# First attention: later weights held until the key weight is in, first products reordered, absolute sums of weights moved three to four loop steps later

## The chip, the cores and the metric

One Trainium2 chip, all 8 cores of it. Every core runs the same program on its own slice of the tokens. The metric is the device time of one execution in microseconds, that of the slowest core.

## The reference

Four layers over x [4, 256, 256] with a context of the same shape, each added to x behind a layer norm:

```python
x = x + L0_xattn(layernorm(x), ctx, ctx, mask, w_q, w_k, w_v, w_o, b_o)
x = x + L0_ffn(layernorm(x), w1, w2, w3)
x = x + L1_xattn(layernorm(x), ctx, ...)
x = x + L1_ffn(layernorm(x), ...)
```

The change lies in the first layer, and in the weights' absolute means that the second one needs:

```python
# L0_xattn: 32 heads of 8 values in 8 groups that share keys and values
q = (Q @ w_q.T).reshape(B, S, G, HG, HD)
k = (K @ w_k.T).reshape(B, S, G, HD)
v = (V @ w_v.T).reshape(B, S, G, HD)
scores = einsum('bnghd,bmgd->bnghm', q, k) / sqrt(HD)   # -inf at padding and above the diagonal
out = einsum('bnghm,bmgd->bnghd', softmax(scores), v).reshape(B, S, D)
return out @ w_o.T + b_o
# L0_ffn: every weight is rounded to -1, 0 or 1 times its mean absolute value
scale = 1.0 / clip(mean(abs(w)), 1e-5, None)
```

## The kernel before, in words

The program is one function per layer: `first_attention`, `first_ffn`, `second_attention` and the last one. Inside each there is one instruction stream per engine, written out by hand in a block; the streams meet only in semaphores, and each engine and each DMA queue works strictly in its written order. So the order of the work around the change is the order of the lines.

**Loads.** SP issues x, wk, wv, the two masks, then the large weights one behind the other (WVC, WKC, w12, w3, WK, WV, WQ, tables, WO, WA, WG). ScalarE issues the context CT, wq, cols (scales and biases per row), wo and bo on its own queue. GpSimd issues tri (the causal mask) and mask1. wk and wv count on the same semaphore, `s_wk`. On core 6 wk is issued at 1.22 us, wv at 1.72, w3 at 6.80.

**Prologue.** TensorE runs warm-up products (`keep_warm`, L85) and then waits for CT and for both wk and wv (`s_wk` at 32). It makes the keys of all groups (L521, 64 rows), transposes the normalised x (L527), and goes on to the stacking products. Keys and queries are split into three bf16 terms each, and small selection products stack the terms of a group along the rows, so that one bf16 product later has the accuracy of f32. For the keys VectorE makes the terms: masks (L423, L424), then L427, L429, L431 behind ScalarE's first copy (L357). TensorE stacks two pairs of key groups (`stack_keys`, L533), six products for a pair; VectorE brings them out of PSUM into Km (`keys(0)`, `keys(1)`, L436, two instructions each). Then come the query products (L564), their three terms (ScalarE L362, VectorE L445 to L449, once for each half of the heads), the value product (L568), whose result VectorE takes to Vaug (L454), and the first stacked queries (L539, ScalarE L372). GpSimd meanwhile fills selection matrices and identities, splits CT into two bf16 parts (L335, L337) and then, weight by weight as they land, the large weights (L842).

**Loop.** G0 + 2 = 10 steps over the 8 groups, with TensorE, ScalarE and VectorE each one or two steps apart. In step s TensorE makes three tiles of scores of group s (`maxima`, L581 to L586), of which VectorE takes the row maxima (L468); it makes the transposed scores of group s - 2 (`scores`, L606 to L613), which ScalarE exponentiates (L393); it stacks the next queries or keys (`stacks`, brought out by ScalarE, L372 to L375) and turns the maxima of group s - 1 (L597), which VectorE copies into Qt (L481). The products with the values follow in two halves (`products`, L622 and L624). Between these stand sums that only the second layer needs: ScalarE takes the absolute sums of w1 and w2 (L399, four instructions in steps 0 to 3), VectorE those of w3 (L489, two in steps 0 and 1). In step 8 one product (L660) adds them up.

Of the kernel before, what the change touches and what calls it, by code (L numbers as in the profile page):

```python
# [8 lines left out]
ALU = mybir.AluOpType  # L9
# [3 lines left out]
P = 128  # L13
S, D = 256, 256
TB = S // P
# [213 lines left out]
def first_attention(p):  # L229
# [13 lines left out]
    with ExitStack() as c:  # L243
# [20 lines left out]
        bank = [p.pair[i // 2][:, i % 2 * 512:(i % 2 + 1) * 512] for i in range(8)]  # L264
        (s_x, s_ct, s_wk, s_wq, s_wo, s_m, s_cols, s_eng, s_zero, s_pick, s_var, s_sd, s_xn, s_dch, s_tr, s_xT, s_v, s_va, s_k, s_khi, s_kp, s_q, s_qhi, s_qp,
         s_valid, s_st, s_sk, s_kk, s_aq, s_cts, s_a, s_fa, s_nt, s_mr, s_s, s_e, s_pv, s_ot, s_t, s_ao, s_aoT, s_aot, s_y, s_xr, s_tern, s_abs, s_warm, s_tot) = \
            p.sems(c, "x0 ct0 wk0 wq0 wo0 m0 cols0 eng0 zero0 pick0 var0 sd0 xn0 dch0 tr0 xT0 v0 va0 k0 khi0 kp0 q0 qhi0 qp0 "
                      "valid0 st0 sk0 kk0 aq0 cts0 a0 fa0 nt0 mr0 s0 e0 pv0 ot0 t0 ao0 aoT0 aot0 y0 xr0 tern0 abs0 warm0 tot0")
        p.spent = range(s_x.num, s_tot.num + 1)

        with nc.Block() as block:  # L271
            @block.sync
            def _(sp):
                sp.dma_start(p.X[:, :, :], a["x"].rearrange("(t p) d -> p t d", p=P)).then_inc(s_x, 16)
                sp.dma_start(wk[:, :, :], a["wk0T"].rearrange("(k p) n -> p k n", p=P)).then_inc(s_wk, 16)
                sp.dma_start(wv[:, :, :], a["wv0T"].rearrange("(k p) n -> p k n", p=P)).then_inc(s_wk, 16)
                sp.dma_start(mask_i[:, :], a["mask_tok"]).then_inc(s_m, 16)
                sp.dma_start(mask_r[KR:KR + 1, :], a["mask_row"]).then_inc(s_m, 16)
                load_weights(p, sp, "WVC WKC")
                sp.dma_start(p.w12, a["w12T"].rearrange("(k p) n -> p k n", p=P)).then_inc(p.loaded["w12"], 16)  # L280
                sp.dma_start(p.w3, a["w3T"].rearrange("(k p) n -> p k n", p=P)).then_inc(p.loaded["w3"], 16)
                load_weights(p, sp, "WK WV WQ")
                sp.dma_start(p.ropeK[:, :, :], a["ropeK"]).then_inc(p.loaded["rope"], 16)
                sp.dma_start(p.ropeQ[:, :, :], a["ropeQ"]).then_inc(p.loaded["rope"], 16)
                sp.dma_start(p.qkw[:, :], a["qkw"]).then_inc(p.loaded["qkw"], 16)
                sp.dma_start(p.sel[:, :, :], a["sel"]).then_inc(p.loaded["sel"], 16)
                sp.dma_start(p.confT[:, :, :], a["confT"].rearrange("(k p) e -> p k e", p=P)).then_inc(p.loaded["conf"], 16)
                sp.dma_start(p.confb[:, :], a["confb"]).then_inc(p.loaded["conf"], 16)
                sp.dma_start(p.wealth[:, :], a["wealth"]).then_inc(p.loaded["conf"], 16)
                load_weights(p, sp, "WO WA WG")  # L290

            @block.gpsimd
            def _(g):
# [39 lines left out]

                g.wait_ge(s_ct, 16)
                g.tensor_copy(p.CTS[:, 0, :, :], CT[:, :, :]).then_inc(s_cts, 1)  # L335
                g.wait_ge(s_cts, 1)
# [9 lines left out]
            def _(act):  # L346
                act.dma_start(CT[:, :, :], a["ctxT"].rearrange("(k p) n -> p k n", p=P)).then_inc(s_ct, 16)
                act.dma_start(wq[:, :, :], a["wq0T"].rearrange("(k p) n -> p k n", p=P)).then_inc(s_wq, 16)
                act.dma_start(cols[:, :], a["cols"]).then_inc(s_cols, 16)
                act.dma_start(wo[:, :, :], a["wo0T"].rearrange("(k p) n -> p k n", p=P)).then_inc(s_wo, 16)  # L350
                act.dma_start(bo[:, :], a["bo0"]).then_inc(s_wo, 16)
                act.wait_ge(s_eng, 3)
# [7 lines left out]
                for h in range(2):  # L360
                    act.wait_ge(s_q, h + 1)
                    act.activation(qp[:, 0, h, :], bank[3 - h][:, 0:S], ACT.Copy, scale=HD0 ** -0.5).then_inc(s_qhi, 1)  # L362
                act.wait_ge(s_cols, 16)
                done = 0

# [20 lines left out]
                for s in range(G0 + 2):  # L386
                    if s >= 2:
                        g = s - 2
                        if g >= SLOTS:
                            act.wait_ge(s_pv, 1)  # L390
                        for i in range(3):
                            act.wait_ge(s_s, 3 * g + i + 1)
                            act.activation(exps(g)[:, i, :], bank[i][:, :], ACT.Exp).then_inc(s_e, 1)  # L393
                    if s + 1 < len(JOBS):
                        stacked(s + 1)
                    if s < len(ABS):
                        m, k = ABS[s]
                        act.wait_ge(p.loaded["w12"], 16)
                        act.activation(p.W12[:, k, m * HID0:(m + 1) * HID0], p.w12[:, k, m * HID0:(m + 1) * HID0], ACT.Abs,  # L399
                                       accum_out=p.asum[:, m, k:k + 1]).then_inc(s_abs, 1)  # L400
                    if s == 6:
                        held(0)
# [8 lines left out]
            def _(v):  # L411
# [28 lines left out]
                keys(0)  # L440
                keys(1)

                for h in range(2):
# [39 lines left out]
                for g in range(G0):  # L483
                    maxima(g)
                    if g >= 1:
                        rows(g - 1)
                    if g < 2:
                        v.wait_ge(p.loaded["w3"], 16)
                        v.tensor_reduce(p.asum[:, 2, g:g + 1], p.w3[:, 3 * g:3 * g + 3, :], AX.XY, ALU.add, apply_absolute_value=True).then_inc(s_abs, 1)  # L489
                rows(G0 - 1)  # L490
# [24 lines left out]
            def _(pe):  # L515
                pe.wait_ge(s_warm, 1)
                keep_warm(p, pe, bank[7][:, :], 9)
                pe.wait_ge(s_ct, 16)
                pe.wait_ge(s_wk, 32)
                for k in range(KD):  # L520
# [24 lines left out]
                def stacks(step):  # L545
                    nonlocal jobs
                    for kind, i in JOBS[step]:
# [5 lines left out]
                        jobs += 1  # L553

                pe.wait_ge(s_pick, 2 * len(TERMS0) + 1)
                pe.wait_ge(s_kp, 3)
                pe.wait_ge(s_valid, 4)
                for b in range(2):
                    stack_keys(b, bank[4 + b], s_sk)
                pe.wait_ge(s_wq, 16)  # L560
                pe.wait_ge(s_xT, 1)
                for h in range(2):
                    for k in range(KD):
                        mm = pe.matmul(bank[3 - h][:, 0:S], wq[:, k, h * P:(h + 1) * P], xT[:, k, :], start=(k == 0), stop=(k == KD - 1))  # L564
                    mm.then_inc(s_q, 1)
                for t in range(TB):
                    for k in range(KD):
                        mm = pe.matmul(bank[0][:, t * KR:(t + 1) * KR], CT[:, k, t * P:(t + 1) * P], wv[:, k, :], start=(k == 0), stop=(k == KD - 1))  # L568
                mm.then_inc(s_v, 1)
                pe.wait_ge(s_qp, 3)  # L570
# [64 lines left out]

                pe.wait_ge(s_kk, 2 * 2)
                pe.wait_ge(s_va, 1)
                for s in range(G0 + 2):
                    if s < G0:
                        pe.wait_ge(s_aq, (1, 2, 3, 5, 6, 8, 9, 10)[s])  # L640
                        maxima(s, (0, 1))
# [1152 lines left out]
```

## Time and profile before

| | us |
|---|---|
| median of 3 runs (lowest, highest) | 207.63 (207.59, 208.06) |
| the profiled execution | 207.99 |
| its span on the slowest core (core 6) | 206.2 |
| spans of the eight cores | 203.0 to 206.2 |

The span is the time from the first to the last instruction of a core. The engines' busy times in that span are TensorE 183.4, VectorE 139.4, ScalarE 95.8 and GpSimd 94.6 us. The first attention takes about the first 70 us, the second layer ends near 89, the third near 157.

### The profile page before, as it was taken

How to read it: one execution, taken by the hardware profiler on the slowest of the kernel's cores; microseconds unless marked ns; L12 is line 12 of the kernel's file. 1: busy time of each engine (PE TensorE's matmuls, PEld its weight loads, DVE VectorE, ACT ScalarE, POOL GpSimd, SP SyncE). 2: the span in 40 equal slices, each digit the busy share in tenths (PEclk: the TensorE clock that was granted, in tenths of full speed). 3: DMA queues.
4: the chain of work that ended last, by engine and by line, in shares of the span. 5: the costliest groups of instructions: out<-in, count | busy, mean ns of one | idle time of the engine just before them, and what ended most of it. 6: DMA issues, size and time to landing. Idle time of an engine off the chain costs nothing.

```text
span 206.2 us, 3895 instructions; the slowest of 8 cores (203.0 to 206.2 us)
## 1 busy us (share of the span) xinstructions
PE 183.4 (89%) x1521; PEld 133.0 (64%) x1521; DVE 139.4 (68%) x316; ACT 95.8 (46%) x197; POOL 94.6 (46%) x111
## 2 busy tenths in 40 slices
PE   7069889999799799969899988999999999999994
PEld 2038665764546474529785566677876997888872
DVE  6356589685597569855998657858465761856673
ACT  2010349985634563523438567564637464322320
POOL 8996338999200000034068999999990000000000
PEclk9855899999999999999999999999999999999999
DMA  5999999990000000019999200000000000000000
GB/s 152 228 307 337 316 271 332 312 298 34 2 3 0 0 0 0 3 51 279 295 307 343 80 0 0 3 0 0 3 2 0 3 3 0 3 0 2 3 0 25
DMA packets 11608, 20.61 MB, mean 100 GB/s; under 512 B 1732, under 2 KB 7494, under 8 KB 11334
## 3 DMA queue, kind: packets, MB, share of 16 engines
q1 hardware_dynamic: 10374, 19.48, 30.5%
q10 hardware_dynamic: 928, 0.79, 1.5%
q0 software_dynamic: 288, 0.10, 0.4%
q8 instruction: 12, 0.20, 0.4%
q14 instruction: 6, 0.05, 0.1%
HBM read 20.33 MB, written 0.13 MB: 99 GB/s over the span
## 4 chain that ended last, share of the span: by engine, by line
PE 38%; DVE 9%; ACT 7%; issue 2%; DVEq 0%
PE d L1664 9%; PE d L1679 4%; PE c L1283 3%; ACT E L1032 3%; PE c L1315 3%; PE c L1258 2%; PE d L1613 2%; DVE ropeT L1129 2%; PE d L1599 1%; PE c L1270 1%; PE d L85 1%; ACT ropeT L1040 1%; PE d L1673 1%; PE c L1237 1%; PE c L1302 1%
## 5 line engine op out<-in xcount | busy, mean ns | idle before, releaser
L842 POOL TENSOR_TENSOR kv_room<-kv_room 128x512 bf16<-128x512 f32 x6 | 6.5, 1118 | 30.5 <-DVE xn L109 20.4
L468 DVE TENSOR_REDUCE NM<-pair 128x2 bf16<-128x512 f32 (+1 forms) x24 | 15.8, 688 | 5.9 <-PE pair L583 3.8
L1664 PE MATMUL d<-zm,WB 128*128 128x256 bf16 x168 | 19.3, 273 | 0.0
L1664 PEld LDWEIGHTS d<-zm,WB 128*128 128x128 bf16 x168 | 16.3, 98 | 1.9
L1032 ACT ACTIVATE E<-c,bias,rq 128x512 f32<-128x512 f32 x16 | 12.3, 773 | 4.9 <-DVE bias L1120 4.9
L1129 DVE TENSOR_TENSOR ropeT<-c,ropeT 128x512 bf16<-128x512 f32 x16 | 10.7, 685 | 5.6 <-ACT ropeT L1040 5.6
L842 POOL TENSOR_TENSOR WB<-WB 128x448 bf16<-128x448 f32 x16 | 14.3, 937 | 0.0
L1040 ACT ACTIVATE ropeT<-c 128x512 bf16<-128x512 f32 x16 | 9.2, 598 | 9.4 <-PE c L1270 9.4
L1258 PE MATMUL c<-kv_room,QT 128*128 128x512 bf16 x48 | 13.0, 388 | 0.1
L85 PE MATMUL pair<-warm 128*128 128x512 bf16 x36 | 10.8, 443 | 1.3 <-POOL warm L294 1.3
L79 ACT ACT_TABLE_LOAD x8 | 10.3, 1283 | 3.4 <-issue 3.3
L1283 PE MATMUL c<-kv_room,ropeT 128*128 128x128 bf16 x144 | 10.1, 219 | 1.2 <-DVE ropeT L1129 1.2
L1283 PEld LDWEIGHTS c<-kv_room,ropeT 128*128 128x128 bf16 x144 | 8.9, 96 | 2.8 <-DVE ropeT L1129 1.8
L1115 DVE TENSOR_REDUCE nm<-c 128x1 f32<-128x512 f32 x16 | 10.5, 682 | 0.1
L1679 PE MATMUL d<-WQ,WDA 128*128 128x256 bf16 x84 | 10.3, 273 | 0.0
L1270 PE MATMUL c<-identf,E 128*128 128x128 f32 x64 | 9.1, 273 | 0.0
L393 ACT ACTIVATE kv_room<-pair 128x512 f32<-128x512 f32 x15 | 8.0, 619 | 2.5 <-PE pair L607 2.5
L1679 PEld LDWEIGHTS d<-WQ,WDA 128*128 128x128 bf16 x84 | 8.1, 98 | 1.3 <-DVE WQ L1556 0.2
L842 POOL TENSOR_TENSOR WQ<-WQ 128x4096 bf16<-128x4096 f32 x1 | 7.0, 7017 | 4.1 <-DMA WQ<-WQ_in 4.1
L481 DVE CAST Qt<-pair 2x512 bf16<-2x512 f32 x8 | 5.6, 697 | 3.9 <-PE pair L597 3.8
L372 ACT ACTIVATE Qt<-pair,cols 99x512 bf16<-99x512 f32 x8 | 5.6, 708 | 5.4 <-PE pair L539 5.4
L716 POOL MEMSET less<- 128x1 f32 x1 | 0.1, 103 | 17.3 <-POOLq L271 17.3
(310 smaller groups left out, 486.5 us busy)
## 6 DMA issues: line engine op xcount, KB each, us to landing
WB<-WB_in SPq DMA_DIRECT2D x1, 3584.0 KB, 16.3
WQ<-WQ_in SPq DMA_DIRECT2D x1, 2048.0 KB, 15.9
WO<-WO_in SPq DMA_DIRECT2D x1, 2048.0 KB, 19.8
WG<-WG_in SPq DMA_DIRECT2D x1, 1792.0 KB, 15.4
WDA<-WDA_in SPq DMA_DIRECT2D x1, 1792.0 KB, 25.3
raw<-w12T_in SPq DMA_DIRECT2D x1, 1408.0 KB, 14.3
WA<-WA_in SPq DMA_DIRECT2D x1, 1024.0 KB, 22.6
WD<-WD_in SPq DMA_DIRECT2D x1, 896.0 KB, 20.0
```

Source lines behind the costliest of these rows:

```text
L85: pe.matmul(out, p.warm[:, 0:P], p.warm[:, :], start=True, stop=True)
L468: v.tensor_reduce(out, src, AX.X, ALU.max, negate=True).then_inc(s_fa, 1)
L842: return g.tensor_tensor(half(words, 1), words_f32(words), half(words, 0), ALU.subtract)
L1032: act.activation(E[:, u % 2, h, :], Sb(h)[:, :], ACT.Exp, bias=bias[:, u % 2, h:h + 1], scale=rq[:, 1, REP1 * u + h:REP1 * u + h + 1], acc ...
L1040: act.activation(PTs[:, i % 4, 0, :], turned(u, k)[:, :], ACT.Copy).then_inc(s_phi, 1)
L1115: ch.add(v.tensor_reduce(nm[:, u % 2, h:h + 1], Sb(h)[:, :], AX.X, ALU.max, negate=True))
L1129: v.tensor_tensor(PTs[:, i % 4, 1, :], turned(u, k)[:, :], PTs[:, i % 4, 0, :], ALU.subtract).then_inc(s_plo, 1)
L1258: pe.matmul(Sb(h)[:, :], half(QT[:, REP1 * u + h, :, :], x), half(p.KT[:, u, :, :], y), start=(i == 0), stop=False)
L1270: mm = pe.transpose(turned(u, k)[:, h * P:(h + 1) * P], E[:, u % 2, h, k * P:(k + 1) * P], p.identf[:, :])
L1283: mm = pe.matmul(bank[6][:, h * P:(h + 1) * P], PTs[:, i % 4, x, h * P:(h + 1) * P], half(p.V[:, k, u * HD1:(u + 1) * HD1, :], y), start=( ...
L1664: mm = pe.matmul(lora(m, w), half(p.WB[:, w, t, m * P:(m + 1) * P, :], x), zm[:, y, w, t, :], start=(i == 0), stop=(i == 3 * ET1 - 1))
L1679: mm = pe.matmul(ranks(t), half(p.WDA[:, m, t * P:(t + 1) * P, :], x), HW[:, y, m, :], start=(m == 0 and i == 0), stop=(m == MT1 - 1 and i ...
```

## The change

- SP issues x, wq and the masks, then waits until wk is in (`s_wk` at 16), and only then issues the large weights. wo and bo go from ScalarE's queue to SP's, behind WV.
- ScalarE's queue carries CT, wk, cols and wv; wv has a semaphore of its own (`s_wv`).
- GpSimd waits for the sixth query term (`s_qp` at 6) before it splits CT.
- TensorE runs 15 warm-up products in place of 9, waits for CT and wk alone ahead of the key product, then after the transposes waits for wv and makes the value product, stacks the first pair of key groups, makes the query products, and stacks the second pair behind them.
- The second pair of key groups is brought into Km by ScalarE (scale and bias as in the later pairs), no longer by VectorE.
- TensorE's waits ahead of the loop are split: Km before step 0, Vaug only before step 2.
- ScalarE's four absolute sums run in steps 3 to 6, VectorE's two in steps 4 and 5.

```diff
             def _(sp):
                 sp.dma_start(p.X[:, :, :], a["x"].rearrange("(t p) d -> p t d", p=P)).then_inc(s_x, 16)
-                sp.dma_start(wk[:, :, :], a["wk0T"].rearrange("(k p) n -> p k n", p=P)).then_inc(s_wk, 16)
-                sp.dma_start(wv[:, :, :], a["wv0T"].rearrange("(k p) n -> p k n", p=P)).then_inc(s_wk, 16)
+                sp.dma_start(wq[:, :, :], a["wq0T"].rearrange("(k p) n -> p k n", p=P)).then_inc(s_wq, 16)
+                sp.dma_start(mask_r[KR:KR + 1, :], a["mask_row"]).then_inc(s_m, 16)
                 sp.dma_start(mask_i[:, :], a["mask_tok"]).then_inc(s_m, 16)
-                sp.dma_start(mask_r[KR:KR + 1, :], a["mask_row"]).then_inc(s_m, 16)
+                sp.wait_ge(s_wk, 16)
                 load_weights(p, sp, "WVC WKC")
...
-                load_weights(p, sp, "WK WV WQ")
+                load_weights(p, sp, "WK WV")
+                sp.dma_start(wo[:, :, :], a["wo0T"].rearrange("(k p) n -> p k n", p=P)).then_inc(s_wo, 16)
+                sp.dma_start(bo[:, :], a["bo0"]).then_inc(s_wo, 16)
+                load_weights(p, sp, "WQ")
...
                 g.wait_ge(s_ct, 16)
+                g.wait_ge(s_qp, 6)
                 g.tensor_copy(p.CTS[:, 0, :, :], CT[:, :, :]).then_inc(s_cts, 1)
...
                 act.dma_start(CT[:, :, :], a["ctxT"].rearrange("(k p) n -> p k n", p=P)).then_inc(s_ct, 16)
-                act.dma_start(wq[:, :, :], a["wq0T"].rearrange("(k p) n -> p k n", p=P)).then_inc(s_wq, 16)
+                act.dma_start(wk[:, :, :], a["wk0T"].rearrange("(k p) n -> p k n", p=P)).then_inc(s_wk, 16)
                 act.dma_start(cols[:, :], a["cols"]).then_inc(s_cols, 16)
-                act.dma_start(wo[:, :, :], a["wo0T"].rearrange("(k p) n -> p k n", p=P)).then_inc(s_wo, 16)
-                act.dma_start(bo[:, :], a["bo0"]).then_inc(s_wo, 16)
+                act.dma_start(wv[:, :, :], a["wv0T"].rearrange("(k p) n -> p k n", p=P)).then_inc(s_wv, 16)
...
                 act.wait_ge(s_cols, 16)
+                act.wait_ge(s_sk, 2)
+                for e in range(2):
+                    act.activation(Km[:, e, 2:4, :], bank[5][0:ROWS, :].rearrange("p (g n) -> p g n", g=2), ACT.Identity,
+                                   scale=cols[:, e:e + 1], bias=cols[:, 2 + e:3 + e]).then_inc(s_ka, 1)
...
-                    if s < len(ABS):
-                        m, k = ABS[s]
+                    if 3 <= s < 3 + len(ABS):
+                        m, k = ABS[s - 3]
...
                 keys(0)
-                keys(1)
-
...
-                    if g < 2:
+                    if 4 <= g < 6:
                         v.wait_ge(p.loaded["w3"], 16)
-                        v.tensor_reduce(p.asum[:, 2, g:g + 1], p.w3[:, 3 * g:3 * g + 3, :], AX.XY, ALU.add, apply_absolute_value=True).then_inc(s_abs, 1)
+                        v.tensor_reduce(p.asum[:, 2, g - 4:g - 3], p.w3[:, 3 * (g - 4):3 * (g - 4) + 3, :], AX.XY, ALU.add, apply_absolute_value=True).then_inc(s_abs, 1)
...
-                keep_warm(p, pe, bank[7][:, :], 9)
+                keep_warm(p, pe, bank[7][:, :], 15)
                 pe.wait_ge(s_ct, 16)
-                pe.wait_ge(s_wk, 32)
+                pe.wait_ge(s_wk, 16)
...
+                pe.wait_ge(s_wv, 16)
+                for t in range(TB):
+                    for k in range(KD):
+                        mm = pe.matmul(bank[0][:, t * KR:(t + 1) * KR], CT[:, k, t * P:(t + 1) * P], wv[:, k, :], start=(k == 0), stop=(k == KD - 1))
+                mm.then_inc(s_v, 1)
...
-                for b in range(2):
-                    stack_keys(b, bank[4 + b], s_sk)
+                stack_keys(0, bank[4], s_sk)
...
-                for t in range(TB):
-                    for k in range(KD):
-                        mm = pe.matmul(bank[0][:, t * KR:(t + 1) * KR], CT[:, k, t * P:(t + 1) * P], wv[:, k, :], start=(k == 0), stop=(k == KD - 1))
-                mm.then_inc(s_v, 1)
+                stack_keys(1, bank[5], s_sk)
                 pe.wait_ge(s_qp, 3)
                 stacks(0)
...
-                pe.wait_ge(s_kk, 2 * 2)
-                pe.wait_ge(s_va, 1)
                 for s in range(G0 + 2):
+                    if s == 0:
+                        pe.wait_ge(s_kk, 2)
+                        pe.wait_ge(s_ka, 2)
+                    if s == 2:
+                        pe.wait_ge(s_va, 1)
```

## Rows read from the trace of the kernel before

**Rows 1.** Spans of the cores: us from first to last instruction

```profile
core 1: 204.8 us, clock 0.967
core 6: 206.2 us, clock 0.967
```

**Rows 2.** Waits of core 6, first 60 us: total us, times, longest

```profile
PE pair L521 <- DMA wv<-wv0T_in: 5.0, 1, 5.0
...
POOL WK L842 <- DMA WK<-WK_in: 5.1, 1, 5.1
...
ACT pick_words L383 <- PE pair L624: 2.5, 1, 2.5
```

**Rows 3.** DMA issues of core 6: KB, us from issue to landing

```profile
raw<-w3T_in SPq DMA_DIRECT2D x1, 768.0 KB, 15.2
...
wk<-wk0T_in SPq DMA_DIRECT2D x1, 64.0 KB, 4.5
wv<-wv0T_in SPq DMA_DIRECT2D x1, 64.0 KB, 8.5
```

**Rows 4.** Timeline, core 6, 0 to 25 us: start, us, instruction, [idle before]

```profile
1.30 4.02 PE L85 MATMUL pair<-warm 128*128 128x512 bf16 x9 [1.30 <-POOL warm L294]
...
10.33 1.94 PE L521 MATMUL pair<-CT,wk 128*64 128x256 f32 x4 [5.00 <-DMA wv<-wv0T_in]
...
15.23 2.77 PE L533 MATMUL pair<-kp,pick_words 65*99 65x256 bf16 x12 [1.92 <-issue]
...
17.79 3.62 PE L564 MATMUL pair<-xT,wq 128*128 128x256 f32 x8
...
21.20 1.70 PE L568 MATMUL pair<-wv,CT 128*128 128x64 f32 x8
...
23.66 1.28 ACT L372 ACTIVATE Qt<-pair,cols 99x512 bf16<-99x512 f32 x2 [1.83 <-PE pair L539]
...
24.50 0.38 PE L581 MATMUL pair<-tri,identb 128*128 128x512 bf16 x1 [0.28 <-ACT Qt L372]
```

**Rows 5.** Timeline, core 2, 7 to 18 us

```profile
7.93 1.13 DVE L109 TENSOR_SCALAR xn<-X,ln_mv,ln_rs 128x256 f32<-128x256 f32 x2
...
10.45 0.28 DVE L423 TENSOR_SCALAR kp<-mask_r 1x256 bf16<-1x256 int32 x1 [1.39 <-DMA mask_r<-mask_row_in]
...
12.57 0.42 DVE L427 TENSOR_TENSOR kr<-pair,kp 64x256 f32<-64x256 f32 x1 [1.63 <-ACT kp L357]
...
13.34 0.71 DVE L431 TENSOR_TENSOR kp<-kr,kp 64x256 bf16<-64x256 f32 x1
...
14.15 1.49 PE L533 MATMUL pair<-kp,pick_words 65*99 65x256 bf16 x12 [0.98 <-issue]
...
15.47 1.89 PE L564 MATMUL pair<-xT,wq 128*128 128x256 f32 x8
```

**Rows 6.** Timeline, core 1, loop start and second half of PV

```profile
21.58 0.38 PE L581 MATMUL pair<-tri,identb 128*128 128x512 bf16 x1 [0.28 <-ACT Qt L372]
...
56.71 1.07 PE L622 MATMUL pair<-PT,Vaug 128*32 128x512 f32 x2
```

**Rows 7.** Timeline, core 6, loop steps 1 to 7 and GpSimd's last split

```profile
30.47 0.78 ACT L374 ACTIVATE Km<-pair,cols 99x512 bf16<-99x512 f32 x1
...
31.43 0.95 DVE L489 TENSOR_REDUCE asum<-raw 128x1 f32<-128x768 f32 x1
...
31.81 0.79 ACT L399 ACTIVATE W<-raw 128x704 bf16<-128x704 f32 x1
...
33.15 0.10 PEld L585 LDWEIGHTS pair<-Km,Qt 99*128 99x128 bf16 x1 [0.72 <-DVE NM L468]
...
41.76 0.70 DVE L481 CAST Qt<-pair 2x512 bf16<-2x512 f32 x1 [0.19 <-PE pair L597]
...
44.15 0.69 DVE L468 TENSOR_REDUCE NM<-pair 128x2 bf16<-128x512 f32 x1 [0.37 <-PE pair L586]
...
45.02 0.70 DVE L481 CAST Qt<-pair 2x512 bf16<-2x512 f32 x1 [0.19 <-PE pair L597]
...
49.44 3.59 POOL L842 TENSOR_TENSOR WA<-WA 128x2048 bf16<-128x2048 f32 x1
```

More of the change, by code:

```diff
@@ L264, in first_attention @@
         bank = [p.pair[i // 2][:, i % 2 * 512:(i % 2 + 1) * 512] for i in range(8)]
[L265 to L268, printed above, removed]
+        (s_x, s_ct, s_wk, s_wv, s_wq, s_wo, s_m, s_cols, s_eng, s_zero, s_pick, s_var, s_sd, s_xn, s_dch, s_tr, s_xT, s_v, s_va, s_k, s_khi, s_kp, s_q, s_qhi, s_qp,
+         s_valid, s_st, s_sk, s_kk, s_ka, s_aq, s_cts, s_a, s_fa, s_nt, s_mr, s_s, s_e, s_pv, s_ot, s_t, s_ao, s_aoT, s_aot, s_y, s_xr, s_tern, s_abs, s_warm, s_tot) = \
+            p.sems(c, "x0 ct0 wk0 wv0 wq0 wo0 m0 cols0 eng0 zero0 pick0 var0 sd0 xn0 dch0 tr0 xT0 v0 va0 k0 khi0 kp0 q0 qhi0 qp0 "
+                      "valid0 st0 sk0 kk0 ka0 aq0 cts0 a0 fa0 nt0 mr0 s0 e0 pv0 ot0 t0 ao0 aoT0 aot0 y0 xr0 tern0 abs0 warm0 tot0")
         p.spent = range(s_x.num, s_tot.num + 1)
```

## The prediction

> **What bounds the kernel now.** The profiled execution took 207.99 us; its span is 206.2 us, on core 6 [rows 1], so 1.79 us lie around it. The median of the runs is 207.63, 0.36 below. The change touches only the first attention, so I read that stage first in the waits: the largest wait of TensorE ahead of the loop is for a transfer, 5.0 us for wv [rows 2]. The first product (L521) needs only ctx and wk, but its semaphore counts wk and wv together. The DMA view says why that costs: wk landed 4.5 us after its issue, wv 8.5 [rows 3], thus at 5.7 and 10.2 us.
>
> The timeline shows what hangs on it. The warm-up products end at 5.3, L521 starts at 10.33, and the loop over the groups (first L581) starts at 24.50 [rows 4]. I call that moment T0. The other cores run the same steps earlier: T0 is 21.58 on core 1 [rows 6]. What follows T0 is nearly fixed: 206.2 - 24.50 = 181.7 on core 6, and 204.8 - 21.58 = 183.2 on core 1. The 1.5 us more of core 1 are where the PV products of the second half begin: its first two L622 take 1.07 us [rows 6], about 0.6 on core 6; TensorE ran at the lower of its two levels there. Cores 4 and 7 show the same, so three cores of eight. Hence the form of the sum: span = the worst core's T0, plus 181.7 or 183.2, plus what the loop itself gains or loses.
>
> **The prologue after the change, on the worst kind of core.** Core 2 is such a core: its x lands late, and its normalised x is ready only at 7.93 + 1.13 = 9.06 [rows 5]. (Half of the cores have it this late, the others earlier.)
> - *TensorE's start.* wk now goes second on ACT's queue, at about 1.25 us instead of 1.22; it should land as before, at 5.7 on core 6 and within a microsecond of that on the others. Fifteen warm-up products replace nine. Nine took 4.02 us [rows 4], 0.43 each, so fifteen end between 6.6 (if the last six run at the higher level) and 7.7. L521 starts there, some 3 us earlier than now. At the higher level it needs 1 us and ends at 7.6, so on this core x is later than the keys. (All at the lower level it ends at 9.6; that belongs to the first rival.)
> - *Masks.* They wait today until 10.45 [rows 5]. They leave SP's queue ahead of the big loads, which are now held until wk is in. My estimate is 7 to 9, between wk's 5.7 and wv's 10.2, and thus under the cover of x. Bounds: at wk's landing, or at 10.45 as now; the latter adds 1.4 us to the sum.
> - *Key terms on VectorE*, behind x: the masks, L423's 0.28 and one smaller, 0.49 together; then L427's start to L431's end, 12.57 to 14.05, 1.48 [rows 5]. That is with GpSimd running beside it; the new wait puts GpSimd's split of ctx behind the sixth query term, but other GpSimd work stays, so I keep the number. Keys ready: 9.06 + 0.49 + 1.48 = 11.03.
> - *TensorE's chain*: six stacking products, eight query products, six stacking products. At the higher level, by starts on core 2: 15.47 - 14.15 = 1.32 for twelve stacking products, thus 0.66 for six; the eight queries by their 1.89 less 0.16 of drain, 1.73 [rows 5]. With 0.10 to start and 0.17 to drain: 11.03 + 0.10 + 0.66 + 1.73 + 0.66 + 0.17 = 14.35. The value product (1 to 1.7 us) now runs ahead of these, in the gap up to 11.1, if wv is in by then. That is its cover; without it, it costs itself in full.
> - *ScalarE* now makes the second pair of keys: from 30.47 to the next instruction at 31.81, and 0.1 to finish, 1.45 us [rows 7]; until 15.83 with 0.03 between. VectorE is relieved of it: it has one pair (some 1.5) behind 11.9 and three query terms (1.2), done by 14.8, so it does not set T0.
> - *Loop start*: from the first Qt (23.66) to L581 (24.50) 0.84 [rows 4]. T0 = 15.83 + 0.84 = 16.67.
>
> The same chain at the lower level: twelve stacking products 17.79 - 15.23 = 2.56, thus 1.28 for six; the queries 3.62 less 0.2 [rows 4]. 1.28 + 3.42 + 1.28 instead of 3.05 is 2.9 more: T0 = 19.6. On a core with early x the key product sets the start: 7.6, 0.4 for its copy on ScalarE, 1.48 for the terms, so keys at 9.5 and T0 = 15.1. I take 16.7: the warm-up reaches now up to the first product, and the broken stretch of TensorE is shorter than today.
>
> **The loop.** VectorE's two absolute sums of w3 (0.95 each, [rows 7]) leave steps 0 and 1 and come in steps 4 and 5. In step 1 TensorE waited 0.72 for VectorE right behind one of them (L585 at 33.15 [rows 7]), and in step 0 VectorE would start some 0.45 earlier: up to 1.2 gained. In steps 4 and 5 VectorE idles only 0.37 (ahead of L468 at 44.15 [rows 7]), so 0.95 costs 0.58, twice: 1.16 lost. Net 0, bounds -1.2 (hidden) and +1.2 (nothing gained early). ScalarE's four sums (0.79 each and a short read behind it [rows 7]) leave steps 0 to 3 for 3 to 6; step 3 keeps its price, the one in step 6 falls in the 2.5 us for which ScalarE waits on PV [rows 2], and the two between push the exponentials by 1 to 2 us, whose readers come later. Nothing. The point of both moves is that their loads are there: w3 landed at 22.0 (6.80 + 15.2, [rows 3]); held some 2.7 us longer that is 24.7, while step 0 would end at 19.3.
>
> **What else is moved.** The hold shifts SP's whole tail (WVC to WG) by about 2.7 us at the start, less later, as the DMA engines are full. GpSimd, moved behind the query terms, begins its splits at some 15; it waited 5.1 us for WK [rows 2], so both early splits fit before WK. wo goes from ACT's queue to SP's, behind WV, and is read only at the end of the stage. All at nothing; if GpSimd's cover were gone, the stage's end would have to wait for its last split, now at 53.0 (49.44 + 3.59 [rows 7]) while the second half's PV products stand at 56.71 and later [rows 6].
>
> **The landing of wv.** It landed 8.5 us after its issue, third on SP's queue and with the big loads right behind it [rows 3]; it now goes out fourth on ACT's, at about 2.5 us, before they are released. The nearest rows are wk's 4.5 and its own 8.5, so it lands between 7.0 and 11.0; I take 7.5 to 9, as nothing large is in flight until wk is in, and then the value product is covered. The Trainium skill (DMA: Bandwidth & Descriptors, section Queues, rings and completion order) says that a DMA engine takes turns between the queues that have work, packet by packet; by that rule a wv on another queue than the big loads alternates with them once they are out, and the sum would be that of the second rival. No row here shows that order.
>
> **Sum.** 16.7 + 183.2 + 0.1 = 200.0 us of span, 6.2 less than now: 207.99 - 6.2 = 201.8, and 0.36 lower for the median of the runs: **201.4 us**.
>
> **Rivals.**
> - *TensorE stays at its lower level through the query products* on the worst core. For: the twelve stacking products took 2.77 us on six of eight cores [rows 4] and 1.49 on two [rows 5]. Against: they stand today behind 5 us without a product. With 19.6 + 0.1 + 181.7 or 183.2 the span is 201.4 or 202.9, the time 202.8 or 204.3. Chance 0.25.
> - *wv lands late*: the released loads share the DMA engines with it, and TensorE's key stacking, which now stands behind the value product, waits. For: today it is the last of the first loads to land, 4.5 us behind wk. Against: it has no large load ahead of it. Landing at 10.2 as now, and 1.7 of value product at the lower level: stacking starts at 11.9 instead of 11.1, so 202.2; landing at 11.0, 203.0. Chance 0.12.
> - *x lands early*, since less is in flight: T0 = 15.1 with the masks in time: 196.9 or 198.4 of span, 198.3 or 199.8 in time. Chance 0.18.
> - *The gain is not there or turns*: the loop starts at the lower level and stays there. Of a step's 3.26 us (the Qt rows at 41.76 and 45.02) TensorE's chain is all but the 0.70 of the row copy [rows 7], and would nearly double: 2.5 more. It decides from three steps on. With four: 19.6 + 183.2 + 10 = 212.8 of span, 214.2. For: today the loop starts behind 6 us of unbroken products; then it will start behind gaps. Against: slower products fill the gaps themselves. Chance 0.05.
>
> **How the numbers follow.** The forecast has 0.40; its time stands as the predicted one. The range takes in the rivals but the last and the far ends: 198.8 to 204.3. A measurement of this kernel can tell about 0.3% (0.6 us) from no change. Slower by more than that: the last rival and a share for what I have not seen, 0.06; within it 0.02; faster 0.92.
>
> **What would show it.** L521 behind the warm-up at 6.6 to 7.7, without a wait for wv; L423 ahead of 9; L533 first at about 11; the first L581 between 15 and 17.5 on every core; steps 4 and 5 at 3.8 instead of 3.26. The forecast is wrong if the first L581 stays above 20, if TensorE waits for wv over 2 us, or if the stretch from the first L581 to the end grows beyond 184.

## The result, and the profile of the changed kernel

The changed kernel takes 209.22 us (median of 20 runs, 207.52 to 219.95), the kernel before beside it 207.62 (20 runs, 206.91 to 208.45). The ratio is 1.0067, with a 95% interval of 1.0042 to 1.0092: slower by 0.7%, where 201.4 us and faster was forecast. The profiled execution took 209.2 us. (A few executions of any kernel come out several per cent longer, often with one die slower than the other; the far highest values here and below are such, and the ratios leave them out.)

The loop starts 8 us earlier, as forecast, and all of it is lost again before the second layer. The cores' spans (us from first to last instruction) already say that it depends on the core; before they lay within 203.0 to 206.2:

```profile
core 3: 205.7 us, clock 0.983
core 4: 201.1 us, clock 0.992
...
core 6: 207.4 us, clock 0.984
core 7: 201.0 us, clock 0.992
```

The timeline of core 6 up to the loop (start, us, instruction, idle before it). Lines have moved: L526 was L521, L538 was L533, L573 was L564, L587 was L581, L369 is ScalarE's new part.

```profile
1.30 5.11 PE L85 MATMUL pair<-warm 128*128 128x512 bf16 x15 [1.30 <-POOL warm L297]
7.49 1.05 PE L526 MATMUL pair<-CT,wk 128*64 128x256 f32 x4 [1.07 <-DMA wk<-wk0T_in]
...
8.96 1.00 PE L563 MATMUL pair<-wv,CT 128*128 128x64 f32 x8
10.98 0.83 PE L538 MATMUL pair<-kp,pick_words 65*99 65x256 bf16 x6 [1.02 <-POOL pickw L327]
11.65 1.89 PE L573 MATMUL pair<-xT,wq 128*128 128x256 f32 x8
...
16.47 0.38 PE L587 MATMUL pair<-tri,identb 128*128 128x512 bf16 x1 [0.33 <-ACT Qt L379]
...
7.40 0.79 DVE L109 TENSOR_SCALAR xn<-X,ln_mv,ln_rs 128x256 f32<-128x256 f32 x2
8.22 0.30 DVE L430 TENSOR_SCALAR kp<-mask_r 1x256 bf16<-1x256 int32 x1
...
14.30 1.45 ACT L369 ACTIVATE Km<-pair,cols 99x512 bf16<-99x512 f32 x2 [0.34 <-PE pair L538]
```

Set beside [rows 4], the products are those of the same lines at about half the time: the key product 1.05 us for 1.94, the queries 1.89 for 3.62. TensorE waits 1.07 us for wk and not at all for wv. The loop starts at 16.47 instead of 24.50; on the other cores between 14.92 and 16.84.

What the hold does to the loads, in the view of the DMA issues (KB, us to landing) of core 6:

```profile
WO<-WO_in SPq DMA_DIRECT2D x1, 2048.0 KB, 21.0
...
wk<-wk0T_in ACTq DMA_DIRECT2D x1, 64.0 KB, 6.1
wv<-wv0T_in ACTq DMA_DIRECT2D x1, 64.0 KB, 5.4
```

wk is issued at 1.26 and lands at 7.4, later than before (5.7); wv, issued at 2.48, lands at 7.9 (10.2). SP gets to the first large weight at 7.37 instead of 3.13. WO lands at 46.9, before at 41.0.

The end of the stage on core 6, the large f32 split of WO and WA on GpSimd and then VectorE's rounding of the layer's weights (L501, L505; these were L496, L500):

```profile
46.92 7.02 POOL L851 TENSOR_TENSOR WO<-WO 128x4096 bf16<-128x4096 f32 x1 [1.50 <-DMA WO<-WO_in]
53.89 3.60 POOL L851 TENSOR_TENSOR WA<-WA 128x2048 bf16<-128x2048 f32 x1
...
49.38 0.29 DVE L481 TENSOR_TENSOR xn<-pair,rinv 128x128 f32<-128x128 f32 x1
49.59 0.15 DVE L500 TENSOR_REDUCE mean<-pair 128x3 f32<-128x6 f32 x1
49.78 4.18 DVE L501 TENSOR_SCALAR mean<-mean 128x3 f32<-128x3 f32 x1
...
54.20 5.83 DVE L505 TENSOR_SCALAR raw<-raw,inv 128x1408 f32<-128x1408 f32 x3
```

And the kernel before, same core, same work (L496, L500); its two splits ended at 49.48 and 53.03, ahead of both:

```profile
57.55 0.17 DVE L496 TENSOR_SCALAR mean<-mean 128x3 f32<-128x3 f32 x1
...
57.97 2.75 DVE L500 TENSOR_SCALAR raw<-raw,inv 128x1408 f32<-128x1408 f32 x3
```

An instruction on 128x3 values takes 4.18 us where it took 0.17: it ends at 53.96, and the split of WO at 53.94. The three scalings behind it take 5.83 instead of 2.75, beside the split of WA. The first of the three starts at 54.20 and ends only at 58.24, behind the end of WA's split at 57.49; the other two take their usual time. That is 4.0 + 3.1 = 7.1 us. VectorE's instructions that read PSUM (L481, L500) are not longer while the same split runs.

What hangs on VectorE (the second half's normalisation, L480 and L481, written behind the rounding) comes at 64.01 instead of 64.69, so 7.4 of the 8.0 us are gone. TensorE has nothing meanwhile. Timeline of core 6, and the stretches 54 to 63, 63 to 69 and 69 to 72 us (length, busy time of PE, PEld, DVE, ACT, POOL, granted clock of TensorE, DMA share, GB/s):

```profile
65.13 1.11 PE L684 MATMUL pair<-identf,xn 128*128 128x128 f32 x4 [7.06 <-DVE xn L481]
...
67.32 3.04 PE L690 MATMUL pair<-wo,wq 128*128 128x256 f32 x8
```

```profile
54.00:63.00 9.00, 4.08 (x34) 2.54 (x26) 8.90 (x8) 1.69 (x3) 3.50 (x1) 0.99 0.00 0
63.00:69.00 6.00, 3.65 (x10) 2.80 (x12) 2.01 (x7) 2.69 (x5) 0.00 (x0) 0.50 0.00 0
69.00:72.00 3.00, 1.75 (x7) 1.03 (x6) 1.95 (x6) 0.48 (x2) 0.10 (x1) 0.89 0.00 0
```

Behind 7 us without a product the granted clock is 0.50, the 1.2 GHz level (before: 1.00 in all three stretches), and the products with wo take 3.04 us instead of 1.99. From the normalisation to the start of the second layer it takes 71.57 - 64.01 = 7.56 us instead of 70.36 - 64.69 = 5.67, so the lower level costs 1.9 us in all. The second layer starts at 71.57 instead of 70.36; from there to the end both kernels take 135.8 us. On cores 0, 4 and 7 the split of WO starts 4.0 to 5.0 us earlier; the same meeting costs 2.7 to 4.5 us there, the products with wo take 1.99, and the spans are 201.0 to 201.5.

### The profile page after: what moved, and what is told of

Read it like the earlier page. It is cut to its first block, busy times and chain, and to the rows that moved or that the text cites. A ratio compares the mean times of both kernels' runs of the same rounds, so it can differ in the third digit from the quotient of the medians.

```text
span 207.4 us, 3898 instructions; the slowest of 8 cores (201.0 to 207.4 us)
## 1 busy us (share of the span) xinstructions
PE 180.7 (87%) x1517; PEld 131.4 (63%) x1527; DVE 144.1 (69%) x314; ACT 97.2 (47%) x199; POOL 94.8 (46%) x111
## 4 chain that ended last, share of the span: by engine, by line
PE 38%; DVE 9%; ACT 7%; issue 2%; DVEq 0%
PE d L1673 9%; PE d L1688 4%; PE c L1292 3%; ACT E L1041 3%; PE c L1324 3%; PE d L1622 2%; PE c L1267 2%; DVE ropeT L1138 2%; PE d L1608 1%; PE c L1279 1%; ACT ropeT L1049 1%; PE d L85 1%; PE d L1682 1%; PE c L1246 1%; PE c L1311 1%
## 5 line engine op out<-in xcount | busy, mean ns | idle before, releaser
L851 POOL TENSOR_TENSOR kv_room<-kv_room 128x512 bf16<-128x512 f32 x6 | 6.5, 1118 | 30.5 <-DVE xn L109 20.4
L1673 PEld LDWEIGHTS d<-zm,WB 128*128 128x128 bf16 x168 | 16.3, 98 | 1.9
L85 PE MATMUL pair<-warm 128*128 128x512 bf16 x39 | 11.7, 445 | 1.8 <-POOL warm L297 1.3
L1267 PE MATMUL c<-kv_room,QT 128*128 128x512 bf16 x44 | 12.1, 387 | 0.4
L85 PEld LDWEIGHTS pair<-warm 128*128 128x128 bf16 x42 | 4.5, 114 | 7.1 <-issue 3.4
L851 POOL TENSOR_TENSOR WO<-WO 128x4096 bf16<-128x4096 f32 x1 | 7.0, 7017 | 1.5 <-DMA WO<-WO_in 1.5
## 6 DMA issues: line engine op xcount, KB each, us to landing
WB<-WB_in SPq DMA_DIRECT2D x1, 3584.0 KB, 16.8
```

The source lines that it names most:

```text
L85: pe.matmul(out, p.warm[:, 0:P], p.warm[:, :], start=True, stop=True)
L851: return g.tensor_tensor(half(words, 1), words_f32(words), half(words, 0), ALU.subtract)
L1267: pe.matmul(Sb(h)[:, :], half(QT[:, REP1 * u + h, :, :], x), half(p.KT[:, u, :, :], y), start=(i == 0), stop=False)
L1673: mm = pe.matmul(lora(m, w), half(p.WB[:, w, t, m * P:(m + 1) * P, :], x), zm[:, y, w, t, :], start=(i == 0), stop=(i == 3 * ET1 - 1))
```

## The experiments

**Theory 1**: the prologue's gain is real; it is lost where VectorE's rounding now stands beside GpSimd's splits. **Theory 2**: the hold, or the later loads by themselves, take it back. All kernels below compute the reference's result in full. The first four ran on one chip (kernel before there: 208.0).

**b_late_wo**, the kernel before with its splits pushed into the rounding, and nothing else:

```diff
+                g.wait_ge(s_nt, G0)
                 split_weights(p, g, "WO WA")
```

> The kernel before with one wait more: GpSimd starts its last two weight splits (WO, WA) only when the eighth group's maxima are turned, at about 55 us, so that they run beside VectorE's rounding of the weights; no transfer moves. Theory 1 (VectorE's instructions on SBUF alone stand while a GpSimd split of this kind runs): L496 (128x3) takes 4 to 7 us instead of 0.17, the three L500 5 to 6 us instead of 2.75, and the time grows by 6 to 8 us, to 213.5 to 216. Rival theory 2 (what slowed them was transfers landing in SBUF later than before, WO and WA): no transfer moves here, L496 stays at 0.2 and the time within 1 us of 207.6, up to the stage's end, which GpSimd reaches at 66, ahead of TensorE.

Measured: 217.98 us (216.5 to 221.82), ratio 1.0437 (1.0348 to 1.0525), 2 us above the range given. The profiled execution was the longest of the four. Core 6:

```profile
52.75 7.02 POOL L843 TENSOR_TENSOR WO<-WO 128x4096 bf16<-128x4096 f32 x1 [8.42 <-PE pair L598]
...
54.60 5.18 DVE L497 TENSOR_SCALAR mean<-mean 128x3 f32<-128x3 f32 x1
...
60.03 5.83 DVE L501 TENSOR_SCALAR raw<-raw,inv 128x1408 f32<-128x1408 f32 x3
```

On all eight cores these two take 5.18 and 5.83 us (0.17 and 2.75 before). The edit moves no transfer: on core 6 WO lands at 41.6 us, before at 41.0, 11 us ahead of its split. The overlap alone makes the cost, 5.0 + 3.1 = 8.1 us, and more than all of the change's: the products with wo took 2.2 to 3.6 us, so the lower level comes with it.

**a_splits_moved**, the changed kernel with both splits out of the rounding's way:

```diff
-                split_weights(p, g, "WO WA")
+                g.wait_ge(s_tern, 12)
+                split_weights(p, g, "WO")
...
             context_gpsimd(p, g)
+            g.wait_ge(s_kdiag, 1)
+            split_weights(p, g, "WA")
```

> The changed kernel, but GpSimd's split of WO waits until VectorE's rounding of the weights is done, and that of WA stands in the second attention behind its diagonal matrices, where GpSimd waits 10 us. Loads are as in the changed kernel. Theory 1: L501 back at 0.2 us and L505 at 2.75, the first attention ends at 63 to 65 instead of 71.5 us, time 200 to 203. Theory 2 (landing transfers): L501 and L505 stay long, as WO still lands at 47, and the time stays at 208 to 210 or grows.

Measured: 205.73 (205.55 to 205.86), ratio 0.9872 (0.9811 to 0.9932). L502 and L506 (the same two instructions) take 0.17 and 2.75 on all cores, and the second layer starts between 63.2 and 65.0. The loss is undone, but not all of it comes out at the end, and the time stays above the 200 to 203 given: from there to the end six cores need 138.8 to 139.4 us instead of 135.8.

**a_no_hold**, the changed kernel without SP's wait:

```diff
-                sp.wait_ge(s_wk, 16)
                 load_weights(p, sp, "WVC WKC")
```

> The changed kernel without SP's wait for wk: large loads go out at 2.5 us as before. Theory 1: WO lands some 4 to 6 us earlier, its split ends at about 49 to 50, so L501 is short and only the split of WA stands against the rounding: 203 to 206, less what a later wk, x and masks give back at the start (first L587 at 17 to 19 instead of 16.5). If the hold is worth what it should be at the start and costs nothing later, as the prediction had it: 2 us slower than the changed kernel.

Measured: 208.45 (206.61 to 219.83), ratio 1.0000 (0.9954 to 1.0046). The loop starts between 16.8 and 22.2 us instead of 14.9 to 16.8; in return the split of WO starts at 42.2 to 45.4, and the 128x3 instruction takes 0.2 to 3.4 us, the scalings 2.75 on seven cores. Two effects of opposite sign, so this run alone cannot price the hold.

**a_cts_early**, the changed kernel without GpSimd's wait for the query terms:

```diff
                 g.wait_ge(s_ct, 16)
-                g.wait_ge(s_qp, 6)
```

> The changed kernel without GpSimd's wait for the sixth query term: the split of ctx runs from about 13 us, beside the query terms. Theory 1: one or two of the query terms' instructions on SBUF alone (L452) take 0.5 to 1.7 us instead of 0.29, so the loop starts 0 to 1.2 us later; nothing else moves, as GpSimd waits for WK and WO either way. The time is within 1 us of the changed kernel.

Measured: 210.16 (209.16 to 211.71), ratio 1.0109 (1.0079 to 1.0139). On core 3 GpSimd's split of ctx runs from 14.18 to 15.33, and VectorE's third query term, started at 14.29, takes 1.33 us instead of 0.43. It is the same kind of meeting, smaller. The loop starts between 15.2 and 20.0, and from there to the product of the totals it takes 32.4 to 35.2 us instead of 32.15, where the expectation had nothing else move; what lengthens the loop was not followed up. As a time the wait's worth is not shown: the interval overlaps that of the changed kernel (1.0042 to 1.0092), which ran on another chip.

The second batch shares one kernel before (207.67). **fix** puts only WO behind the rounding, and WA, half its size, ahead of it:

```diff
-                load_weights(p, sp, "WO WA WG")
+                load_weights(p, sp, "WA WO WG")
...
-                split_weights(p, g, "WO WA")
+                split_weights(p, g, "WA")
+                g.wait_ge(s_tern, 12)
+                split_weights(p, g, "WO")
```

> The changed kernel with WA loaded and split ahead of WO, and the split of WO behind VectorE's rounding of the weights (its twelfth step). Theory 1 (a GpSimd split blocks VectorE's instructions on SBUF alone): WA's 3.6 us fit between the tables' end at 45.4 and the rounding at 49.8, WO's 7.0 us run from 57 to 64; the first attention ends at 64 to 65 with GpSimd last, and 135.8 us follow as in the kernel before: span 200 to 201, time 201.5 to 203. If the 3 us that the version with moved splits lost behind the first attention were not due to WA's new place there, they stay: 205 to 206.

Measured: 205.51 (204.45 to 205.85), ratio 0.9878 (0.9833 to 0.9922). No better than a_splits_moved, so the 3 us lost later were not WA's new place, as I had written. The stage boundary shows them. The end of GpSimd's WO split (core 3) and the first product behind the boundary on cores 3 and 0:

```profile
57.71 7.02 POOL L853 TENSOR_TENSOR WO<-WO 128x4096 bf16<-128x4096 f32 x1 [8.58 <-DVE W L513]
...
65.26 2.71 PE L868 MATMUL pair<-WVC,CTS 128*128 128x512 bf16 x6 [3.25 <-PEq L271]
```

```profile
63.80 1.51 PE L868 MATMUL pair<-WVC,CTS 128*128 128x512 bf16 x6 [3.26 <-PEq L271]
```

And core 2:

```profile
63.35 1.51 PE L868 MATMUL pair<-WVC,CTS 128*128 128x512 bf16 x6 [1.73 <-PEq L271]
```

All engines meet at the boundary, and now wait for GpSimd's split there. TensorE idles 3.1 to 3.3 us on cores 0, 1, 3, 5 and 7. On four of them (1, 3, 5, 7) it comes out at the lower level, on core 3 with 0.62 granted from 62 to 71 us, and the rest takes 138.6 us; on core 0 it does not, and the rest takes 135.9. On cores 2, 4 and 6 it idles only 1.7 to 1.8 us, as their products with wo come later, and there too the level holds and 135.8 to 135.9 follow. The same rows of the other kernels with this wait say the same: over a_splits_moved, fix, fix_no_hold, fix_9warm and fix_abs_early the granted clock of the next 9 us is below 1.00 on 25 of the 27 cores that idled 3.1 to 3.3 us, and on none of the 13 that idled 1.7 to 1.8.

**fix_no_hold** is fix without SP's wait.

> The kernel of the run called fix, without SP's wait for wk. Now nothing of GpSimd stands against the rounding, so the hold's own worth shows. From the trace of the changed kernel without the hold: the loop starts at 16.8 to 22.2 over the cores instead of 15.1 to 16.8, the worst core 5 us later, and TensorE partly at its lower level: 204 to 207. If the earlier loads were worth more than the late start: below 202.

Measured: 209.95 (207.71 to 211.63), ratio 1.0046 (1.0001 to 1.0091). The loop starts at 16.3 to 21.5. With the contention gone the hold is worth 209.95 - 205.51 = 4.4 us by the medians, and 3.5 us by the two ratios (1.0046 - 0.9878 of 207.67). Theory 2 falls: by itself the hold gains, and what it costs in the changed kernel it costs by moving WO's split further into the rounding.

**fix_9warm** is fix with the old number of warm-up products:

```diff
-                keep_warm(p, pe, bank[7][:, :], 15)
+                keep_warm(p, pe, bank[7][:, :], 9)
```

> The kernel of the run called fix, with 9 warm-up products instead of 15. If the longer warm-up is what holds TensorE's higher level through the prologue: the six stacking products take 1.4 us instead of 0.83 and the eight query products 3.62 instead of 1.89 on several cores, the loop starts up to 3 us later there, time 2 to 3 us above fix. If the closer first product alone does it: the same time as fix within 0.6 us.

Measured: 206.61 (206.13 to 222.35), ratio 0.9941 (0.9909 to 0.9974). Four cores have the loop at 18.3 to 20.4; on core 5 the key product takes 1.94 us and the queries 3.56, both at the lower level, behind 2.95 us of waiting for wk. The six products more are worth about 1.1 us, less than the 2 to 3 given; all ten executions lie above all six of fix.

**fix_abs_early** is fix with the absolute sums in their old steps.

```diff
-                    if 3 <= s < 3 + len(ABS):
-                        m, k = ABS[s - 3]
+                    if s < len(ABS):
+                        m, k = ABS[s]
...
-                    if 4 <= g < 6:
+                    if g < 2:
```

> The kernel of the run called fix, with the absolute sums back in steps 0 to 3 and 0 to 1. Step 0 then ends at about 19 us, w12 lands at 21 and w3 at 25 (8.3 + 12.7 and 8.8 + 16.2 us in the changed kernel): VectorE waits some 5 to 6 us for w3 behind step 0, of which the loop gets back 1.2 in steps 4 and 5: time 3 to 5 us above fix. If the sums' place is indifferent: the same time within 0.6 us.

Measured: 212.57 (212.16 to 213.54), ratio 1.0244 (1.0181 to 1.0308), 7 us above fix where 3 to 5 was given. The waits of core 5 from 14 to 40 us (total, times, longest):

```profile
PE pair L593 <- DVE NM L475: 4.8, 3, 4.0
...
DVE asum L496 <- DMA raw<-w3T_in: 3.0, 1, 3.0
```

From loop start to the product of the totals it takes up to 39.6 us instead of 32.15. Without this move the early loop runs into loads that are not there.

The last two batches. **a_pieces** is the changed kernel with the WO split in 16 instructions and WA in 8, so that VectorE might get its turn between them:

```diff
-                split_weights(p, g, "WO WA")
+                for n, parts in (("WO", [p.WO[:, h:h + 1] for h in range(H1)]),
+                                 ("WA", [p.WA[:, k, w, h * 256:(h + 1) * 256] for k in range(KD) for w in range(2) for h in range(2)])):
...
```

> The changed kernel with the splits of WO and WA cut into 16 and 8 instructions (0.45 us each), same order, same loads. Theory 1 in the form that VectorE waits for the GpSimd instruction that is running, not for the whole split: L501 takes at most 0.6 us instead of up to 4.8, each instruction of L505, L508 and L511 up to 0.45 more than alone, so the rounding takes 9 to 11 us instead of 6.8 alone and 14 beside whole splits: time 204.5 to 207. If it waits as long as GpSimd has more of the kind: 209, as the changed kernel.

Measured: 210.8 (207.64 to 212.48), ratio 0.9974 (0.9862 to 1.0087), missed, and as a time inconclusive, for its kernel before stood at 210.34 on that chip. The profiled execution was the longest of the four, 212.48, with core 7 alone above 206 us. On cores 1 to 6 the 128x3 instruction takes 0.17 to 0.61 us; on core 0 it takes 6.17, and on core 7:

```profile
46.74 9.17 POOL L856 TENSOR_TENSOR WO<-WO 128x256 bf16<-128x256 f32 x16
55.88 4.60 POOL L856 TENSOR_TENSOR WA<-WA 128x256 bf16<-128x256 f32 x8
...
49.78 10.73 DVE L506 TENSOR_SCALAR mean<-mean 128x3 f32<-128x3 f32 x1
60.54 0.18 DVE L507 RECIPROCAL inv<-mean 128x3 f32<-128x3 f32 x1
```

It stands through some eighteen pieces and ends 0.03 us behind the last. On cores 1 to 6 the three scalings then take 3.55 us, for 5.83 beside whole splits. (Pieces also make the splits longer: 9.17 us for 7.02.)

**fix_warm_end** is fix with products that fill the boundary:

```diff
                     mm.then_inc(s_y, 1)
+                keep_warm(p, pe, bank[2][:, :], 13)
```

> The kernel of the run called fix with 13 warm-up products behind the last product of the first attention, where TensorE stands 3.25 us for GpSimd's split of WO. In fix the granted clock falls to 0.5 behind this gap on cores 1, 3, 5 and 7, and these need 138.6 us from the second layer's start to the end, against 135.9 on the others. If the gap makes the fall: no core falls, 135.9 on all, worst span 201 to 201.5, time 202.5 to 203.5. If not: 205.5, as fix.

Measured: 205.16 (203.95 to 229.58), ratio 0.9792 (0.9733 to 0.9851) beside the same 210.34, so I go by its own time. Behind the boundary no core's clock falls any more and six of eight need 135.8 to 135.9 us from there (two 137.5 and 137.6). The second layer still begins only at 63.5 to 66.9, and on two cores the loop at 18.8, so the time hardly moves.

**fix_wo_tail** takes the wait itself away: twelve heads of WO behind the rounding, four in the second layer:

```diff
                 g.wait_ge(s_tern, 12)
-                split_weights(p, g, "WO")
+                split_in_place(g, p.WO[:, 0:12])
...
                 g.memset(less[:, :], -MAGIC).then_inc(s_less, 1)
+                g.wait_ge(s_q, TB)
+                split_in_place(g, p.WO[:, 12:16]).then_inc(p.split_done, 1)
```

> The kernel of the run called fix, with the last 4 of the 16 heads of WO split in the second layer, behind VectorE's quantised input. GpSimd ends the first attention 1.75 us earlier, so TensorE's gap shrinks to 1.5 us, as it was before, and the clock does not fall: the second layer starts at 61.7 to 63.5 us, 135.9 follow: worst span 199 to 200, time 200.5 to 202, the sum of the prediction. If the split in the second layer hits VectorE's chain: up to 1 us more.

Measured: 202.37 (202.08 to 203.82), ratio 0.9688 (0.9629 to 0.9747) beside the 210.34. Because of that neighbour it ran once more, **fix_wo_tail_again**:

> The same kernel as fix_wo_tail, beside an undisturbed kernel before. Its first runs were 202.1 to 203.8 us. If those are its own: 202 to 204 again and a ratio of 0.973 to 0.985 to a kernel before of 207.5 to 208. If they were favoured by their chip: above 204.5, ratio above 0.985. In both cases VectorE's instruction of 128x3 before the rounding stays at about 0.2 us and the three of 128x1408 at 2.75 together on every core.

Measured: 202.38 (201.8 to 204.05) beside 207.89 (206.31 to 222.53), ratio 0.9775 (0.9727 to 0.9823). It is faster than both kernels. TensorE idles 1.25 to 1.61 us at the boundary on all cores, and the level holds there on all. Core 3:

```profile
50.14 0.17 DVE L504 TENSOR_SCALAR mean<-mean 128x3 f32<-128x3 f32 x1
...
50.56 2.75 DVE L508 TENSOR_SCALAR raw<-raw,inv 128x1408 f32<-128x1408 f32 x3
...
63.35 1.51 PE L871 MATMUL pair<-WVC,CTS 128*128 128x512 bf16 x6 [1.61 <-PEq L271]
...
57.52 5.31 POOL L856 TENSOR_TENSOR WO<-WO 128x3072 bf16<-128x3072 f32 x1 [8.08 <-DVE W L514]
...
66.95 1.90 POOL L856 TENSOR_TENSOR WO<-WO 128x1024 bf16<-128x1024 f32 x1 [3.54 <-DVE q L762]
```

From the second layer's start six cores need 135.8 to 135.9 us, cores 3 and 5 137.4. Its spans are 197.3 to 200.8; the forecast's 200.0 for the changed kernel is about what is left once the splits are out of the way.

## Why the prediction was wrong, by its own steps

- **TensorE's start.** Fifteen warm-up products end at 6.41, near the lower bound of 6.6. wk landed at 7.4 instead of 5.7, so TensorE waited 1.07 us; the key product started at 7.49, within the 6.6 to 7.7 given. Only the reason was another.
- **Masks** at 7.4 to 9.1 over the cores, for 7 to 9. **Late x** set the worst core, as said: on core 3 the normalised x is ready at 9.07 (forecast 9.06), the key terms at 11.25 (11.03), the loop at 16.84 (16.67). (The prediction has half of the cores that late; in the trace of the kernel before it is two, cores 1 and 2, and in the changed one core 3 alone.) On core 6 x was ready at 8.19, and there the second key term took 1.00 us instead of 0.28 beside GpSimd's work. The third rival, early x on every core, did not come; on cores 0 and 4 the loop starts at 15.09 and 14.92, for the 15.1 given for that kind.
- **wv** landed at 7.9, within 7.5 to 9, and its product is covered. The second rival did not come. The large loads went out from 7.37 on, 0.5 us ahead of that landing, so no row shows whether the queues took turns.
- **TensorE's level.** The granted level held through the query products (1.89 us); the first rival did not come. fix_9warm shows what it was about: with nine it comes on four cores. Fifteen do not rule it out: in fix_warm_end the query products take 3.0 to 3.1 us on cores 1 and 5, in fix_wo_tail 3.4 on core 5, and the loop starts at 18.5 to 18.8 there.
- **The loop.** 32.15 us from its start to the product of the totals, before 31.90: +0.25 for +0.1. Steps 4 and 5 took 3.88 and 3.72 for 3.8. fix_abs_early prices the move at 7 us if left out; the forecast had argued that the loads would be late and gave no price.
- **What else is moved: "All at nothing".** This step failed. It had GpSimd's last split at 53.0 and looked only at whether it is done before the stage's end. It did not lay the splits over VectorE's timeline. Before, the last one ended at 53.03 and the rounding began at 57.55, 4.5 us behind. Everything on VectorE then moved 8 us up, which brings the rounding to 57.55 - 8.0 = 49.55, into WA's split (49.44 to 53.03), even if the splits stay. They came later besides, ending at 57.49: I had the hold's shift as 2.7 us and less later, and it was 4.2 at SP's first large load (7.37 for 3.13) and 5.9 at WO's landing. The price is 7.1 us on core 6, and 1.9 us more for the level that TensorE loses while it waits. With the loop's 0.25 that makes 9.2, the difference between the 181.7 us that followed the loop's start before and the 190.9 now.
- **The last rival** had the right sign for a wrong reason (the loop at its lower level, which did not come). The 0.06 on slower stood on it and on a share for the unseen; only that share covers what happened. The check I named, the stretch from loop start to the end above 184, gave the answer: 207.4 - 16.47 = 190.9 us on core 6.

What the rows show of the mechanism: beside a GpSimd split, VectorE's 128x3 instruction ends 0.02 to 0.03 us behind the split's end. Core 0: split to 49.94, instruction to 49.97. Core 5: 53.81 and 53.83. Core 7: WA's split to 52.50, 52.53. Not every instruction of VectorE stands. On core 6 of the changed kernel the two sums over w3, which read SBUF as well, take the same time ahead of WQ's split and within it:

```profile
33.48 0.95 DVE L494 TENSOR_REDUCE asum<-raw 128x1 f32<-128x768 f32 x1
...
37.36 0.95 DVE L494 TENSOR_REDUCE asum<-raw 128x1 f32<-128x768 f32 x1
...
34.86 7.02 POOL L851 TENSOR_TENSOR WQ<-WQ 128x4096 bf16<-128x4096 f32 x1 [4.61 <-DMA WQ<-WQ_in]
```

The Trainium skill (SBUF — State Buffer, section Who interferes with whom) says that VectorE and GpSimd share one pair of SBUF ports, that `tensor_scalar` can enter the modes that take it, that `tensor_reduce` cannot, and that whichever comes first has it for its whole instruction. The traces agree: 4.18 us for 0.17 in the one, 0.95 us unchanged in the other. In a_pieces VectorE stood through more than one instruction, some eleven on core 0 and eighteen on core 7. By that rule a loss could have been read from the trace of before: with the rounding at 49.55 and WA's split to 53.03, some 3.3 us even with the splits where they were.

Open stays why TensorE's level held on two of the 27 cores that idled 3.1 to 3.3 us at the boundary, and what gave VectorE its turn on six cores of a_pieces and not on two.

## What to carry to other kernels

When a stage moves earlier on one engine, lay every engine's timeline over the new place, not over the end of the stage: here VectorE's rounding moved 8 us into GpSimd's splits, which nothing in the dependences ties to it. A long GpSimd instruction is best placed where VectorE reads PSUM or has nothing, and where no boundary waits for it. And when loads are held, everything that reads them early must move with it, by as much as the last of them moves and not by the hold at the start.

## What the runs showed of the hardware that was not expected

- A VectorE instruction of 128x3 values took 4.18 and 5.18 us beside GpSimd's splits, 10.73 beside the same work in pieces, and 0.17 without.
- Cutting GpSimd's work into pieces does not give VectorE a turn for certain: with pieces of 0.57 us it got one within 0.6 us on six cores and none on two, until the last piece was done.
- In fix a wait of 3.1 to 3.3 us at a boundary cost 2.7 us more on four cores and nothing more on a fifth; 1.7 to 1.8 us on the other three cost nothing more. The 2.7 us lie in products behind the boundary at the 1.2 GHz level.
